# P transposed on VectorE in 32x32 blocks and moved by DMAs, PV by key block, the Newton step on GpSimd, and another order of the work

### What does this kernel compute?

```python
def local_attention(q, k, v):            # 16 heads of 64, windows of 32 queries, each sees 64 keys
    bq, bk, bv = windows of 32
    bk2, bv2 = (look(bk), look(bv))      # a window's own 32 keys behind the 32 before them
    sim = jnp.einsum('bhwie,bhwje->bhwij', bq, bk2) * QK_SCALE
    sim = jnp.where(mask, -jnp.finfo(sim.dtype).max, sim)
    attn = jax.nn.softmax(sim, -1)       # P
    out = jnp.einsum('bhwij,bhwje->bhwie', attn, bv2)      # PV
    ...
def attn_layer(x, Wqkv, qs, ksc, Wo):
    q, k, v = jnp.split(x @ Wqkv, 3, -1)
    q = l2norm(q) * qs
    k = l2norm(k) * ksc
    q = q * cos * scale + rotate_half(q) * sin * scale
    k = k * cos * inv + rotate_half(k) * sin * inv
    return local_attention(q, k, v) @ Wo
def ffn_layer(...):                      # LayerNorm, W1, a * gelu(gate), W2
for i in range(6):
    x = attn_layer(shift_tokens(x), ...) + x
    x = ffn_layer(shift_tokens(x), ...) + x
```

### What does the change do?

P is no longer transposed by TensorE. VectorE transposes each 32x32 block of P in place of its partitions (`p_turn`, one instruction a tile), and eight DMAs a tile (`p_move`) put the two blocks of 32 keys of every window one above the other in `pw`, on 64 partitions. `outputs` reads `pw`, and its rows of the array are those of a pair of windows (m) where they were those of a head. `pt_copy` on ScalarE is gone, and so is the wait of `shifted` on TensorE's transposes. `bands` moves whole rows of v, half as many DMAs with twice the bytes each. The Newton step goes from three VectorE operations to four on GpSimd. A frame holds parts of four batches, q to q - 3, and all five orders are new.

```diff
-AHEAD = 2
+AHEAD = 4
+MOVES = 16 * 2 * WINS
...
-        vw = sb("vw", [P, 2, WINS, CH])
+        vw = sb("vw", [P, 2, 2, INNER])
-        pT = sb("pT", [P, PAIRS, P])
+        pT = sb("pT", [P, 2, CH])
+        pw = sb("pw", [P, 2, CH])
...
         def _(sp):                      # SyncE: DMA issue
             def bands(q, s):
...
-                for ab in range(2):
-                    low, head = ab * DH, slice(ab * CH, (ab + 1) * CH)
-                    for w in range(1, WINS):
-                        sp.dma_start(vw[low:low + BAND, s, w], v[(w - 1) * WIN:(w + 1) * WIN, s, head]).then_inc(vw_in[s], 16)
...
+                for w in range(1, WINS):
+                    low = w // 2 * BAND
+                    sp.dma_start(vw[low:low + BAND, s, w % 2], v[(w - 1) * WIN:(w + 1) * WIN, s]).then_inc(vw_in[s], 16)
...
+            def p_move(q, s):
+
+                sp.wait_ge(pv_done, q * 2 + (s + CR))
+                sp.sem_inc(pw_free, 1)
+                sp.wait_ge(tr_done, q * 2 + (s + 1 + CR))
+                for w in range(WINS):
+                    for half in range(2):
+                        low = w // 2 * BAND + half * WIN
+                        sp.dma_start(pw[low:low + WIN, w % 2], pT[w * WIN:(w + 1) * WIN, half]).then_inc(pw_in, 16)
...
         def _(pool):                    # GpSimd
+            def newton(q, s):
+                tile = q * 2 + s
+                pool.wait_ge(y0_done, tile + (1 + CR))
+                nc.gpsimd.tensor_tensor(nt[:], z0[:], z0[:], ALU.mult).then_inc(na_done, 1)
+                pool.wait_ge(na_done, tile + (1 + CR))
+                nc.gpsimd.tensor_tensor(nt[:], nt[:], n2g[:], ALU.mult).then_inc(nb_done, 1)
+                pool.wait_ge(nb_done, tile + (1 + CR))
+                nc.gpsimd.tensor_tensor(nt[:], three_halves[:, 0:1].to_broadcast([P, KQ * HPC]), nt[:], ALU.subtract).then_inc(nc_done, 1)
+                pool.wait_ge(nc_done, tile + (1 + CR))
+                pool.wait_ge(rot_done, tile * 2 + CR)
+                nc.gpsimd.tensor_tensor(rn[:], nt[:], z0[:], ALU.mult).then_inc(rn_done, 1)
...
         def _(act):                     # ScalarE
-            def pt_copy(q, s):
-                act.wait_ge(pturn_done, q * 2 + (s + 1 + CR))
-                act.wait_ge(pv_done, q * 2 + (s + CR))
-                nc.scalar.activation(pT[:].rearrange("p (b c) t -> p b (c t)", b=2), po[:], ACT.Copy).then_inc(pt_copied, 1)
...
         def _(dve):                     # VectorE
-            def newton(q, s):
...
+            def p_turn(q, s):
+                dve.wait_ge(norm_done, q * 2 + (s + 1 + CR))
+                dve.wait_ge(pw_in, (q * 2 + s) * MOVES + CR)
+                nc.vector.transpose(pT[:].rearrange("p k (h j) -> p h k j", j=WIN), pr[:, s].rearrange("p c (a k j) -> p (c a) k j", a=2, j=WIN)).then_inc(tr_done, 1)
...
         def _(pe):                      # TensorE
-            def p_turn(q, s):
-                pe.wait_ge(norm_done, q * 2 + (s + 1 + CR))
-                for c in range(PAIRS):
-                    last = nc.tensor.transpose(PO[c // 4][:, c % 4 * P:(c % 4 + 1) * P], pr[:, s, c, :], ident[:])
-                last.then_inc(pturn_done, 1)
-
             def outputs(q, s):
                 pe.wait_ge(vw_in[s], q * VW_PER_TILE[s] + (VW_PER_TILE[s] + CR))
-                pe.wait_ge(pt_copied, q * 2 + (s + 1 + CR))
+                pe.wait_ge(pw_in, (q * 2 + s) * MOVES + (MOVES + CR))
                 pe.sem_inc(pv_begun, 1)
-                for c in range(4):
-                    for w in range(WINS):
-                        col = slice(c * P + w * WIN, c * P + (w + 1) * WIN)
-                        for g in range(2):
+                for c in range(PAIRS):
+                    for w in range(2):
+                        col = slice(c * BAND + w * WIN, c * BAND + (w + 1) * WIN)
+                        for m in range(2):
+                            rows = slice(m * BAND, (m + 1) * BAND)
                             for ab in range(2):
-                                rows, to, pair = slice(ab * DH, (ab + 1) * DH), (g + ab) % 2 * DH, c + 4 * g
-                                last = mm(PO[ab][to:to + DH, col], vw[rows, s, w, pair * DH:(pair + 1) * DH],
-                                          pT[rows, pair, w * WIN:(w + 1) * WIN], start=True, stop=True, skip_group_check=True)
+                                at = ab * CH + c * DH
+                                last = mm(PO[m][ab * DH:(ab + 1) * DH, col], vw[rows, s, w, at:at + DH],
+                                          pw[rows, w, (2 * c + ab) * WIN:(2 * c + ab + 1) * WIN], start=True, stop=True, skip_group_check=True)
                 last.then_inc(pv_done, 1)
...
             def frame(q):
-                ahead, new, one, two = (has(q + 1), has(q), has(q - 1), has(q - 2))
+                ahead, new, one, two, three = (has(q + 1), has(q), has(q - 1), has(q - 2), has(q - 3))
```

More of the change, by code:

```diff
@@ L250, in _ @@
         def _(sp):
-            for s in vw_in:
+            for s in vw_in + [pw_in]:
                 sp.sem_inc(s, CR)
@@ L362, in next_qkv @@
[L362 to L367, removed]
+                for w in range(1, WINS):
+                    low = w // 2 * BAND
+                    sp.dma_start(vw[low:low + BAND, s, w % 2], v[(w - 1) * WIN:(w + 1) * WIN, s]).then_inc(vw_in[s], 16)
+                sp.dma_start(vw[WIN:BAND, s, 0], v[0:WIN, s]).then_inc(vw_in[s], 16)
@@ new lines, in next_qk, with next_v, next_wo, next_w1 @@
+            def next_qk(q, k):
+                L = q // B
+                sp.wait_ge(chunk_done, L * (6 * NT) + (k + 1 - 6 + CR))
+                load_qk(L, k)
+            def next_v(q):
+                sp.wait_ge(chunk_done, q * 12 + CR)
+                load_v(q // B)
+            def next_wo(q):
+                sp.wait_ge(wo_done, q * 2 + CR)
+                load_wo(q // B)
+            def next_w1(q):
+                sp.wait_ge(f_hgb, q * 2 + CR)
+                sp.wait_ge(f_hab, q * 2 + CR)
+                load_w1(q // B)
@@ new lines, in next_w2, with begins, frame @@
+            def next_w2(q):
+                sp.wait_ge(f_z, q * 2 + CR)
+                load_w2(q // B)
+            def begins(p):
+                return isinstance(p, int) and 0 < p < DEPTH * B and p % B == 0
+            def frame(q):
+                ahead, new, one, two = (has(q + 1), has(q), has(q - 1), has(q - 2))
+                if one:
+                    p_move(q - 1, 0)
+                    if begins(q - 1):
+                        next_wo(q - 1)
+                if ahead:
+                    if begins(q + 1):
+                        next_qk(q + 1, 0)
+                        next_qk(q + 1, 1)
+                        next_qk(q + 1, 2)
+                if new:
+                    bands(q, 0)
+                if ahead:
+                    if begins(q + 1):
+                        next_qk(q + 1, 3)
+                if one:
+                    p_move(q - 1, 1)
+                if two:
+                    if begins(q - 2):
+                        next_w2(q - 2)
+                if ahead:
+                    if begins(q + 1):
+                        next_v(q + 1)
+                if one:
+                    if begins(q - 1):
+                        next_w1(q - 1)
+                if new:
+                    bands(q, 1)
@@ L377, in _ @@
             sp.wait_ge(zeroed, 2)
+            load_w1(0)
+            load_wo(0)
+            load_w2(0)
+            q = -1
             for L in range(DEPTH):
[L379 to L382, removed]
+                loop = max(L * B + 3, 2)
+                end = (L + 1) * B - 1
+                for f in range(q, loop):
+                    frame(f)
+                with sp.Fori(loop, end) as f:
+                    frame(f)
+                q = end
+            for f in range(q, DEPTH * B + 2):
+                frame(f)
             for i in range(4):
@@ L514, in frame @@
             def frame(q):
-                ahead, new, one, two = (has(q + 1), has(q), has(q - 1), has(q - 2))
+                new, one, two, three = (has(q), has(q - 1), has(q - 2), has(q - 3))
+                if two:
+                    rotate(q - 2, 1, 1)
+                    normalise(q - 2, 0)
                 if one:
-                    rotary_sum(q - 1, 1, 3)
-                    rotate(q - 1, 1, 0)
-                    rotate(q - 1, 1, 1)
-                if new:
-                    rotary_sum(q, 0, 0)
@@ L522, in frame @@
[L522 to L549, removed]
+                    rotary_sum(q - 1, 0, 0)
+                    rotary_sum(q - 1, 0, 1)
+                    rotary_sum(q - 1, 0, 2)
@@ new lines, in frame @@
+                    rotary_sum(q - 1, 0, 3)
+                    newton(q - 1, 0)
+                    rotate(q - 1, 0, 0)
+                if new:
+                    load_x(q, 0)
+                if three:
+                    ffn_rstd(q - 3)
+                if one:
+                    rotary_sum(q - 1, 1, 0)
```

(200 more changed lines are left out.)

302 lines of the change are left out of this document (92 added, 210 removed).

### What does the profiler show before the change?

The page is one execution under the profiler, slowest core; times in us unless marked ns, Lnnn a source line. Parts: engine busy times, 40 slices in busy tenths (PEclk is TensorE's granted clock), DMA queues, the critical chain, the costliest instruction groups (busy, mean ns, idle before and its releaser), DMA issues. The chain is left out here.

```text
span 3365.5 us, 161808 instructions
## 1 busy us (share of the span) xinstructions
PE 3244.6 (96%) x64406; PEld 2382.4 (71%) x64406; DVE 2574.7 (77%) x3610; ACT 2387.6 (71%) x4352; POOL 2484.7 (74%) x2081
## 2 busy tenths in 40 slices
PE   5589999999999999999999999999999999999996
PEld 4247777777777777777777777777777777777775
DVE  5268787787878778787787878778787877878784
ACT  2257777777777777777777777777777777777774
POOL 2567777777777777777777777777777777777773
PEclk8789999999999999999999999999999999999998
DMA  5022222232222232222222222222222222222221
GB/s 143 27 64 64 62 62 58 59 91 61 65 62 59 58 84 68 62 65 60 59 76 76 60 62 65 58 78 74 59 63 62 62 70 82 58 59 64 63 60 50
DMA packets 156366, 221.85 MB, mean 66 GB/s; under 512 B 31099, under 2 KB 56841, under 8 KB 156325
## 3 DMA queue, kind: packets, MB, share of 16 engines
q1 hardware_dynamic: 156324, 221.31, 24.6%
HBM read 28.20 MB, written 4.24 MB: 10 GB/s over the span
## 5 line engine op out<-in xcount | busy, mean ns | idle before, releaser
L487 POOL TENSOR_TENSOR rsum<-rsum,rn 128x1024 f32<-128x1024 f32 x384 | 726.7, 1903 | 415.5 <-DVE rn L948 415.4
L479 POOL TENSOR_TENSOR rsum<-prod 128x512 f32<-128x512 f32 x768 | 971.8, 1276 | 40.1 <-DVE prod L925 28.3
L925 DVE TENSOR_TENSOR prod<-gp,tables 128x1024 f32<-128x1024 f32 x768 | 920.0, 1218 | 58.1 <-ACT sq L655 44.5
L1207 PE MATMUL gp<-wqkv,yT 128*128 128x512 f32 x1536 | 800.2, 603 | 1.5 <-DVE prod L925 0.9
L655 ACT ACTIVATE sq<-gp 128x512 f32<-128x512 f32 x768 | 459.6, 598 | 171.0 <-PE gp L1207 146.4
L493 POOL TENSOR_TENSOR pr<-pr,pinv 128x1024 f32<-128x1024 f32 x192 | 365.2, 1902 | 211.4 <-DVE pinv L971 211.4
L663 ACT ACTIVATE qT<-tp 128x512 f32<-128x512 f32 x384 | 229.3, 597 | 394.3 <-PE tp L1217 394.0
L1217 PEld LDWEIGHTS tp<-ident,rsum 128*128 128x128 f32 x3072 | 368.6, 142 | 163.0 <-ACT qT L663 63.6
L932 DVE TENSOR_REDUCE n<-sq 128x16 f32<-128x1024 f32 x384 | 457.2, 1211 | 23.6 <-ACT sq L655 23.6
L1217 PE MATMUL tp<-ident,rsum 128*128 128x128 f32 x3072 | 468.9, 276 | 5.4 <-POOL rsum L487 4.0
L1262 PEld LDWEIGHTS zp<-wo,oT 128*128 128x128 f32 x3072 | 375.3, 193 | 92.4 <-issue 91.7
(11 more groups left out here) (234 smaller groups left out, 4826.6 us busy)
## 6 DMA issues: line engine op xcount, KB each, us to landing
vw<-v SPq DMA_DIRECT2D x1152, 128.0 KB, 2.3
vw<-v SPq DMA_DIRECT2D x576, 64.0 KB, 2.0
wqkv<-in_L_ffn_Wqkv SPq DMA_DIRECT2D x24, 256.0 KB, 3.6
wqkv<-in_L_ffn_Wqkv SPq DMA_DIRECT2D x6, 512.0 KB, 4.4
wo<-in_L_ffn_Wo SPq DMA_DIRECT2D x24, 128.0 KB, 2.9
x<-in_L_attn_x SPq DMA_DIRECT2D x4, 512.0 KB, 8.0
out<-x SPq DMA_DIRECT2D x4, 512.0 KB, 4.5
vw<-in_L_ffn_W SPq DMA_DIRECT2D x1, 2046.0 KB
```

Of the source, the lines that this page charges most:

```text
L479: nc.gpsimd.tensor_tensor(rsum[:, c].rearrange("p (h x d) -> p h x d", x=2, d=DH // 2), straight, crossed[:, :, ::-1, :], ALU.add).then_in ...
L487: nc.gpsimd.tensor_tensor(both, both, rn[:, 2 * i * HPC:(2 * i + 2) * HPC, None].to_broadcast([P, 2 * HPC, DH]), ALU.mult).then_inc(rot_do ...
L925: nc.vector.tensor_tensor(prod[:, c % 2].rearrange("p (w h d) -> p w h d", w=2, d=DH), G[c % 2][:, None, :].to_broadcast([P, 2, CH]).rearr ...
L1207: last = mm(G[c % 2], yT[:, s, 0:P], wqkv[:, CHUNK_COL[c]:CHUNK_COL[c] + CH], start=True, stop=True)
```

### How fast was the old version?

| | |
|---|---|
| time, median of 3 runs | 3364.69 us (3362.95 to 3371.83) |
| the profiled execution's own time | 3367.3 us |
| its span in the profile | 3365.5 us |
| granted TensorE clock, mean over the span | 0.984 of full speed |
| busy: TensorE, matmuls (PE) | 3244.6 us (96%) |
| busy: TensorE, weight loads (PEld) | 2382.4 us (71%) |
| busy: VectorE (DVE) | 2574.7 us (77%) |
| busy: GpSimd (POOL) | 2484.7 us (74%) |
| busy: ScalarE (ACT) | 2387.6 us (71%) |
| DMA | 221.85 MB, 24.6% of the 16 engines' span |

### What was expected?

TensorE was taken to bound the kernel in steady frames. 3364.7 - 171 (transposes of P) + 15 (waits) + 10 (fill and drain) = about 3219 us; predicted 3215 us, range 3165 to 3310.

### Did it help?

Change in run time: +0.95%.

The changed kernel took 3400.01 us (median, 3397.52 to 3400.32) beside 3367.8 us for the kernel before in the same runs: a ratio of 1.0095, 95% interval 1.0077 to 1.0112. It is slower by about 32 us, where 3215 us and a range of 3165 to 3310 had been forecast. The profiled execution's span is 3395.6 us, 30 us above that of before.

The account below looks back on a forecast made before the run.

Parts of the forecast that it names:

- What counts is what leaves TensorE's queue: On TensorE, busy 1200 of 1200 us: removing P's transposes saves 192 x 0.89 = 171 us, if other engines can follow.
- I allow 0.15 us a frame for TensorE's waits: TensorE waits now and then for two engines at 86 to 88% in fixed orders: 15 us in all.
- a frame of 30.9 us: Steady frame, 32.66 us before, becomes about 30.9 us once the transposes of P leave TensorE.
- The sums of work: Per frame, VectorE goes from 26.0 to about 27.3 us, GpSimd from 25.1 to about 26.7; ScalarE loses a copy.
- The longer fill and drain: Ahead of and behind the steady frames: 10 us added.
- The rival: PV on TensorE takes 3.0 us, not 2.07, returning 179 us: about 3398 us; chance of slower 0.08.

### Why was the prediction wrong?

**The main cause, in two parts.** First, the work taken from TensorE could not come through, because in the new order TensorE's queue no longer sets the frame alone. In the kernel before, the chain of work that sets the time lies on TensorE for its whole length. In the changed kernel 74% of it does; four times a frame it leaves TensorE, for 8.6 us of a frame of 32.8, and runs over VectorE and ScalarE, for which TensorE then waits. Two trial cuts show what such waits do. With half of the output projection left out of the kernel before (1.78 us a frame, as much as the transposes of P took) the kernel became only 37 us faster where 171 us of work had gone, and its frame went from 32.66 to 32.25 us; the same cut in the changed kernel brought 34 us, though the clamp told of below was shorter in that run too.

Second, one of the four stretches holds a delay that the change made: the clamp of the squared norms, a small VectorE instruction, starts in nearly every frame for one of the two tiles while a GpSimd sum runs, and then takes 1.10 us in place of 0.18. With the clamp written as a reduction and nothing else altered, the kernel took 3358.3 us, 0.28% below the kernel before, where the changed kernel is 0.95% above it. The clamp thus accounts for the whole loss. The missing gain is, as far as the trace tells, in the other three stretches: with the clamp mended the chain still goes off TensorE for 3.7 us of a frame of 32.4, where 30.9 had been forecast. That part is read from the trace; no run took one of these stretches away.

**"What counts is what leaves TensorE's queue" failed.** This was the step that decided the forecast. TensorE was busy for 1200 of 1200 us, and the prediction read that as the only limit, with the others having room at 75 to 79%. A full queue shows that TensorE is a limit; it says nothing of how close the next one is. For a cut at the output projection the next one was 0.4 us a frame away. In the changed kernel the trace shows the limit that took over: from the end of an output projection to the norms and the clamp on VectorE, then Ln, Exp and the copy of v on ScalarE, a projection on TensorE that waited 0.28 us for the copy, a square on ScalarE, a product for which VectorE had stood idle 0.95 us, and TensorE's FFN product, which waited for that product; the rest of the frame runs on TensorE, with two shorter ways over VectorE. Neither VectorE (busy for 85% of the time) nor ScalarE (69%) is full, and the chain is none the shorter for it.

**"I allow 0.15 us a frame for TensorE's waits" was the term mis-sized.** The sum had a frame of 30.9 us plus 0.15; measured were 32.85, that is 1.95 us above 30.9. From start to start, as means of 60 frames, 0.72 us of it stands at the scores of the two tiles and the wait behind them (3.50 us where it was 2.78; the 128 short products of a tile took 1.72 us, median, where they had taken 1.46). Another 0.66 us stands at the transposes of q and k, most of it one wait for VectorE's product, 0.26 us at the projections, and 0.3 us at the smaller parts. Mending the clamp took about 0.5 us of the 1.95 away (32.36 us without its delay).

**The sums of work were right.** The transpose on VectorE took 1.24 us (1.22 estimated) and a Newton operation on GpSimd 0.25 us (0.2). VectorE came to 1023.91 / 1200 x 32.85 = 28.0 us a frame (27.3 forecast; most of the difference is the clamp), GpSimd to 27.0 us (26.7). The longer fill and drain cost about 12 us (10 forecast).

**The rival came out at the right time for a wrong reason.** The prediction named PV, whose neighbouring products now share rows of the array, as the way to 3398 us, and 3400 were measured. That was luck: PV is 2.07 us a tile, as before, and 2.00 us from its start to the next start. The Trainium skill, "TensorEngine Tiling (Array Packing)", section "Key Properties", says that different tiles can execute in parallel; the trace agrees as far as that these pairs lost nothing.

**The bytes of the DMAs were not it.** With each DMA of v and P cut to an eighth of its columns the DMA share fell from 0.40 to 0.07, and the kernel took 3394.3 us, a ratio of 1.0074 with an interval that overlaps the changed kernel's. TensorE waited 3.9 us in all for the moved P.

**What stays open.** Why the scores are longer in the changed kernel is only partly known. Eight added small DMAs a tile in the kernel before lengthened them from 1.46 to 1.55 us (median); the bytes have no part in it; what makes up the rest was not isolated. Once the clamp is mended, the three stretches off TensorE that hold the frame at 32.36 us are read from the trace and not tested. Nor were the parts of the change (the transposes of P, the Newton step on GpSimd, the new order) put in one at a time, so the old order without the transposes of P was not timed.

### What carries over to other kernels?

A full queue on one engine gives the limit of today, not the gain of a cut: leave out as much work of that engine as the change would remove, and time that first; here a cut of the same size said 37 us in place of 171. Make the cut at the place of the change, since another place has other waits beside it: the halved projection was off the chain that remained, and the transposes of P were on it. In a new order, follow the chain of waits through a steady frame and see where it leaves the full engine.

When small instructions are rewritten or the order moves, look at the minimum and the maximum of each beside its mean: the clamp's 0.18 and 1.10 us told what was wrong. A VectorE instruction with two SBUF operands that stands on such a chain should not start while a GpSimd sum runs; a reduction over pairs did the same work in 0.2 us beside the same sum.

### What did the runs show of the hardware that was not expected?

A VectorE instruction of 0.18 us with two SBUF operands took up to 1.16 us when a GpSimd sum was running, and ended 0.05 us behind it. The same clamp as a reduction took 0.206 to 0.222 us in all 192 cases of its run, 98 of which started beside such a sum. The form with one tensor operand in the kernel before was held as well: 93 times it ended 0.03 to 0.04 us behind a GpSimd product.

The 128 short products of a tile's scores took 1.46 us by their own length in 190 of 191 tiles with SyncE hardly ever issuing DMAs beside them, and 1.51 to 1.76 us in steady frames with SyncE issuing eight DMAs of 16 KB (4.96 us for the eight), though the two share no buffer.
